# A two-layer model on one core: gate nets in batches of 4, 2 and 2 beside the first layer prelude, C products of two tiles, B and C split through PSUM

**Trace summary.** One profiled execution on the slowest core, in us unless ns is written; L12 is line 12 of the kernel. 1 busy time (PEld: TensorE's weight loads), 2 busy tenths in 40 slices (PEclk: granted clock), 3 DMA queues, 4 the chain that ended last, 5 costly groups with the idle time before them and its releaser, 6 DMA issues.

```text
span 2879.2 us, 29672 instructions
## 1 busy us (share of the span) xinstructions
PE 1872.8 (65%) x8176; PEld 926.4 (32%) x8176; DVE 1759.5 (61%) x3777; ACT 1389.7 (48%) x2788; POOL 1488.0 (52%) x1460
## 2 busy tenths in 40 slices
PE   5312511999999987898577778355555666555564
PEld 3211300566666554555343332111111111111110
DVE  4402600574645664665535422398999999989998
ACT  3102200454544443534349966565556666655553
POOL 0575377001214453540547500477778878778785
PEclk9655755999999998998778989666676777766667
DMA  9811121366667654663111000444545544445542
GB/s 384 301 46 39 33 74 46 92 180 180 191 173 201 172 158 132 176 180 99 37 29 31 22 0 1 102 110 116 125 111 117 133 116 111 105 115 119 123 116 56
DMA packets 216538, 334.74 MB, mean 116 GB/s; under 512 B 28594, under 2 KB 102324, under 8 KB 215860
## 3 DMA queue, kind: packets, MB, share of 16 engines
q1 hardware_dynamic: 199988, 299.25, 38.2%
q0 software_dynamic: 16384, 33.59, 4.2%
HBM read 221.05 MB, written 111.68 MB: 116 GB/s over the span
## 4 chain that ended last, share of the span: by engine, by line
PE 36%; DVE 19%; ACT 16%; issue 11%; another core or an unknown queue 9%; POOL 8%; DMA 1%; SPq 0%; POOLq 0%; ACTq 0%; DVEq 0%
DVE db L1403 8%; PE pm L947 5%; ACT L106 4%; PE pa L725 4%; PE pm L936 3%; PE pa L746 3%; PE po L765 3%; POOL db L1469 2%; PE pm L1135 2%; PE pb L754 2%; PE pm L1247 2%; PE pb L922 2%; ACT pa L1384 2%; PE pa L773 2%
## 5 line engine op out<-in xcount | busy, mean ns | idle before, releaser
L1403 DVE TENSOR_TENSOR_SCAN db<-pa,db 128x512 f32<-128x512 f32 x512 | 620.0, 1213 | 116.3 <-POOL db L1469 67.6
L1469 POOL TENSOR_TENSOR db<-dur,bb 128x1024 f32<-128x1024 f32 x256 | 600.5, 2371 | 144.4 <-PE pb L1306 118.6
L1384 ACT ACTIVATE pa<-dlr,an 128x510 f32<-128x510 f32 x512 | 345.8, 684 | 398.2 <-DVE db L1403 377.7
L876 POOL TENSOR_SCALAR pr<-pr,rcp 128x128 f32<-128x128 f32 x320 | 145.7, 467 | 560.1 <-DVE rcp L861 557.2
L852 DVE CUSTOM_DVE_ANT_0 sm<-pa,rw_front 128x128 f32<-128x128 f32 (+1 forms) x512 | 161.8, 353 | 396.4 <-remote 179.5
L692 POOL DMA_INDIRECT x_disp<-xt,idx x256 | 247.3, 966 | 210.9 <-DVE p L672 149.7
L991 POOL DMA_INDIRECT yg<-y_disp,idx x256 | 253.6, 991 | 185.0 <-DMA y_disp<-yb 95.5
L829 ACT ACTIVATE pr<-sm,nbi 128x128 f32<-128x128 f32 (+1 forms) x512 | 228.4, 447 | 225.0 <-DVE nbi L852 167.1
L754 PE MATMUL pb<-rw_all,pr 128*128 128x128 f32 x768 | 139.7, 294 | 206.1 <-DVE ptt L846 78.2
L106 ACT ACT_TABLE_LOAD x155 | 198.9, 1283 | 86.4 <-PE pm L1247 32.1
L799 ACT ACTIVATE kt<-pa 128x512 f32<-128x512 f32 x128 | 76.3, 596 | 292.8 <-remote 135.0
(11 more groups left out here) (242 smaller groups left out, 3530.0 us busy)
## 6 DMA issues: line engine op xcount, KB each, us to landing
wb<-in_wexp SPq DMA_DIRECT2D x576, 96.0 KB
x_disp<-yb SPq DMA_DIRECT2D x8, 4608.0 KB, 30.2
xb<-x_disp SPq DMA_DIRECT2D x144, 256.0 KB
y_disp<-yb SPq DMA_DIRECT2D x144, 256.0 KB
bb<-bc_scratch SPq DMA_DIRECT2D x128, 256.0 KB
dlr<-d_scratch SPq DMA_DIRECT2D x128, 256.0 KB, 7.0
dur<-d_scratch SPq DMA_DIRECT2D x128, 256.0 KB, 10.0
d_scratch<-dl SPq DMA_DIRECT2D x16, 512.0 KB, 2.8
```

The costliest lines, as they stand in the source:

```text
L1384: e.e.activation(decay(a).rearrange("p (b l) -> p b l", b=2)[:, :, 1:256], DLR[:, h % 2, i % 4, :].rearrange("p (b l) -> p b l", b=2)[:, : ...
L1403: e.e.tensor_tensor_scan(hk(a), decay(a), hk(a), 0.0, ALU.mult, ALU.add).then_inc(s_scan, 1)
L1469: e.e.tensor_tensor(DB[:, b % ND, :, :], DUR[:, h % 2, 2 * (b % 2):2 * (b % 2) + 2, :], BB[:, b // 2 % 4, :].rearrange("p (o l) -> p o l", ...
```

**Old kernel.**

- median of 3 runs: 2878.56 us (2874.83 to 2887.95)
- the profiled execution: 2881.22 us, span 2879.2 us
- TensorE busy: 1872.8 us (65%)
- VectorE busy: 1759.5 us (61%)
- GpSimd busy: 1488.0 us (52%)
- ScalarE busy: 1389.7 us (48%)

**Task.**

```python
    def _L0_attn_ref(x, W_Q, W_K, W_V, W_O):
        ...
        q = jnp.einsum('ahe,bce->bach', W_Q, x)
        ...
        attn = jax.nn.softmax(masked / np.float32(np.sqrt(D_HEAD)), axis=-1)
        z = jnp.einsum('bacC,baCh->bach', attn, v)
        out = jnp.einsum('aeh,bach->bce', W_O, z)
        return out
    def _L0_ffn_ref(hidden_states, router_w, expert_bias, w_gate, w_down, w_gate_shared, w_down_shared):
        ...
        top_w, top_idx = jax.lax.top_k(probs, TOP_K)
        ...
        h1 = jax.nn.silu(jnp.einsum('th,eih->eti', x, w_gate))
        h1w = h1 * combine.T[:, :, None]
        routed = jnp.einsum('eti,ehi->th', h1w, w_down)
        shared = jax.nn.silu(x @ w_gate_shared.T) @ w_down_shared.T
        return (routed + shared).reshape(B, S, H)
    def _L1_attn_ref(x, in_proj_w, conv_w, conv_b, x_proj_w, dt_w, dt_b, A_log, D_p, out_proj_w, norm_w):
        ...
        def _selective_scan(deltaA, deltaBx, C):

            def step(h, inp):
                dA, dBx, c = inp
                h = dA * h + dBx
                y = jnp.einsum('ben,bn->be', h, c)
                return (h, y)
            h0 = jnp.zeros((deltaA.shape[0], ED, N), dtype=deltaA.dtype)
            _, ys = lax.scan(step, h0, (jnp.moveaxis(deltaA, 1, 0), jnp.moveaxis(deltaBx, 1, 0), jnp.moveaxis(C, 1, 0)))
            return jnp.moveaxis(ys, 0, 1)

        def _mamba_block(xn, p):
            in_w, cw, cb, xp_w, dtw, dtb, A_log, Dp, out_w = p
            xz = jnp.einsum('bld,ed->ble', xn, in_w)
            xi, z = jnp.split(xz, 2, axis=-1)
            xc = _depthwise_causal_conv(jnp.swapaxes(xi, 1, 2), cw, cb)
            u = jax.nn.silu(jnp.swapaxes(xc, 1, 2))
            dbc = jnp.einsum('ble,re->blr', u, xp_w)
            d_r, Bm, Cm = jnp.split(dbc, [R, R + N], axis=-1)
            delta = jax.nn.softplus(jnp.einsum('blr,er->ble', d_r, dtw) + dtb)
            A = -jnp.exp(A_log)
            deltaA = jnp.exp(delta[..., None] * A)
            deltaBx = delta[..., None] * Bm[:, :, None, :] * u[..., None]
            y = _selective_scan(deltaA, deltaBx, Cm)
            y = y + Dp * u
            y = y * jax.nn.silu(z)
            return jnp.einsum('ble,de->bld', y, out_w)
        h = x
        for i in range(NL):
            p = (in_proj_w[i], conv_w[i], conv_b[i], x_proj_w[i], dt_w[i], dt_b[i], A_log[i], D_p[i], out_proj_w[i])
            h = _mamba_block(_rmsnorm(h, norm_w[i]), p) + h
        return h
    def _L1_ffn_ref(x, cn_w1, cn_b1, cn_w2, cn_b2, cn_w3, cn_b3, cn_w4, cn_b4, gc_w1, gc_b1, gc_w2, gc_b2, gc_w3, gc_b3, adaptive_range):
        ...
        def _coupling_net(h, w1, b1, w2, b2, w3, b3, w4, b4):
            h = _gelu(h @ w1 + b1)
            h = _gelu(h @ w2 + b2)
            h = _gelu(h @ w3 + b3)
            return jax.nn.sigmoid(h @ w4 + b4)
        ...
        def _twist(x):
            o_r, o_i, p_r, p_i = jnp.split(x, 4, axis=-1)
            return jnp.concatenate([p_r, -p_i, -o_r, o_i], axis=-1)
        global_context = x.mean(axis=1, keepdims=True)
        gf = _global_net(global_context, gc_w1, gc_b1, gc_w2, gc_b2, gc_w3, gc_b3)
        out = x
        for _ in range(NUM_CYCLES):
            tf = _coupling_net(out, cn_w1, cn_b1, cn_w2, cn_b2, cn_w3, cn_b3, cn_w4, cn_b4)
            combined = 0.7 * gf + 0.3 * tf
            coupling = BASE_COUPLING + adaptive_range * (combined - 0.5) * 2.0
            out = out + coupling * _twist(out)
        return out
    x = L0_attn_x
    xn = _layernorm(x, axis=-1)
    s = _L0_attn_ref(xn, L0_attn_W_Q, L0_attn_W_K, L0_attn_W_V, L0_attn_W_O)
    g = _silu(_L0_ffn_ref(xn, L0_ffn_router_w, L0_ffn_expert_bias, L0_ffn_w_gate, L0_ffn_w_down, L0_ffn_w_gate_shared, L0_ffn_w_down_shared))
    x = x + s * g
    xn = _layernorm(x, axis=-1)
    s = _L1_attn_ref(xn, L1_attn_in_proj_w, L1_attn_conv_w, L1_attn_conv_b, L1_attn_x_proj_w, L1_attn_dt_w, L1_attn_dt_b, L1_attn_A_log, L1_attn_D_p, L1_attn_out_proj_w, L1_attn_norm_w)
    g = _silu(_L1_ffn_ref(xn, L1_ffn_cn_w1, L1_ffn_cn_b1, L1_ffn_cn_w2, L1_ffn_cn_b2, L1_ffn_cn_w3, L1_ffn_cn_b3, L1_ffn_cn_w4, L1_ffn_cn_b4, L1_ffn_gc_w1, L1_ffn_gc_b1, L1_ffn_gc_w2, L1_ffn_gc_b2, L1_ffn_gc_w3, L1_ffn_gc_b3, L1_ffn_adaptive_range))
    x = x + s * g
    return x
```

**Change tried.** The gate network runs in three batches: tiles 0 to 3, 4 and 5, 6 and 7; the last uses the PSUM tiles `PB[0]` and `MB` in place of `FB` and `MB`. The layers' position `T0` moves from 11 to 8.5803, beside the last batch: the first prelude waits for the second batch (`s_gm` of 6) and for all of `X2A`, the drives for all eight gates. VectorE multiplies two tiles by C in one instruction of 128x1024 once both are scanned. The remainders of the B and C split, before a subtraction on GpSimd (`R1`) and one on VectorE (`dve_pre`), are made by products with the identity and its negative in PSUM, copied by ScalarE; the two halves of the delta product now follow each other in `PO`. The rest of the prelude takes later positions; many positions in `PL` are new. The diff, cut:

```diff
-T0 = NG + 3
...
- "net": [7.2386, 8.4094],
- "nets": [0.06, 0.0472],
...
+ "net": [7.254, 7.9318, 8.626],
+ "nets": [0.033, 0.022, 0.0312],
...
+ "layers": 8.5803}
...
-            BB, DB = lb("bb", [128, 4, N]), lb("db", [128, ND, 2, N])
-            TR, TW, TV = (lb(n, [128, 2, N]) for n in ("tr", "tw", "tv"))
+            BB = lb("bb", [128, 4, N])
+            TR, TW = (lb(n, [128, 2, N]) for n in ("tr", "tw"))
+
+            DB, TV = lb("db", [128, ND, 2, N]), lb("tv", [128, 2, N])
...
-            BCF, R1 = lb("bcf", [96, N]), lb("r1", [96, N])
+            BCF = lb("bcf", [96, N])
...
-        def net(j):
-            return (FB, MB)[j % 2]
+        NETS = ((0, 1, 2, 3), (4, 5), (6, 7))
+
+        def net(h, j):
+            return ((FB, MB), (FB, MB), (PB[0], MB))[h][j % 2]
...
-            for h in range(NG // 4):
+            for h, gs in enumerate(NETS):
+                n = len(gs)
...
                 if s == 0:
-                    e.wait_ge(s_gm, NG)
+                    e.wait_ge(s_gm, NETS[2][0])
                 e.wait_ge(s_rsq, s + 1)
...
+                    e.wait_ge(s_cs, s)
...
-                    yield at_pre(s, 0.33 + 0.03 * k)
+                    yield at_pre(s, 0.33 + 0.07 * k)
                     if k == 0:
                         e.wait_ge(s_sz, 2 * s + 2)
                     else:
-                        e.wait_ge(s_bc, s + 1)
+                        e.wait_ge(s_ab, 2 * s + 1)
                     for kk in range(2):
-                        m = e.e.matmul((PO, FB)[k][:, :], DTM[:, li, kk, 128 * k:128 * k + 128], U[:, s % 2, kk, :],
+                        m = e.e.matmul(PO[:, :], DTM[:, li, kk, 128 * k:128 * k + 128], U[:, s % 2, kk, :],
                                        start=kk == 0, stop=kk == 1)
                     m.then_inc(s_dtm, 1)
 
+
+        def pe_parts(e):
+            for s in range(NST):
+                yield at_pre(s, 0.375)
+                e.wait_ge(s_neg, 1)
+                e.wait_ge(s_bc, s + 1)
+                e.e.matmul(FB[0:96, :], w("ident")[0:96, 0:96], BCF[:, :], start=True, stop=False)
+                e.e.matmul(FB[0:96, :], TRI[0:96, 0:96], BC3[:, s % 2, :], start=False, stop=True).then_inc(s_r1, 1)
+                yield at_pre(s, 0.45)
+                e.wait_ge(s_r2, s + 1)
+                e.e.matmul(FB[64:96, :], w("ident")[64:96, 64:96], BCF[64:96, :], start=True, stop=False)
+                e.e.matmul(FB[64:96, :], TRI[64:96, 64:96], BC3[64:96, s % 2, :], start=False, stop=True).then_inc(s_r1, 1)
...
                     e.wait_ge(s_cs, h // 2 + 1)
-                    e.wait_ge(s_cm, 4 * (i - 1))
+                    e.wait_ge(s_cm, 2 * (i - 1))
...
                 else:
-                    e.wait_ge(s_x2, g + 1)
+                    e.wait_ge(s_x2, max(g + 1, NG))
...
-                    yield at_pre(s, 0.365 + 0.02 * k)
+                    yield at_pre(s, 0.365 + 0.07 * k)
                     bias = w("dtb")[:, 2 * li + k:2 * li + k + 1]
                     e.wait_ge(s_dtm, 2 * s + k + 1)
                     e.wait_ge(s_du, s)
                     e.wait_ge(s_sdl, 16 * s)
-                    e.e.activation(TR[:, k, :], (PO, FB)[k][:, :], ACT.Relu, bias=bias)
-                    e.e.activation(DL[:, k, :], (PO, FB)[k][:, :], ACT.Abs, bias=bias).then_inc(s_ab, 1)
-                yield at_pre(s, 0.4)
-                e.wait_ge(s_r1, s + 1)
-                for q in (32, 64):
-                    m = e.e.activation(BC3[q:q + 32, s % 2, :], R1[q:q + 32, :], ACT.Identity)
-                m.then_inc(s_r2, 1)
-                yield at_pre(s, 0.41)
...
+        def act_parts(e):
+            for s in range(NST):
+                yield at_pre(s, 0.4)
+                e.wait_ge(s_r1, 2 * s + 1)
+                for q in (32, 64):
+                    e.e.activation(BC3[q:q + 32, s % 2, :], FB[q:q + 32, :], ACT.Identity)
+                e.e.activation(BCF[64:96, :], FB[64:96, :], ACT.Identity).then_inc(s_r2, 1)
+                yield at_pre(s, 0.49)
+                e.wait_ge(s_r1, 2 * s + 2)
+                e.e.activation(BC3[64:96, s % 2, :], FB[64:96, :], ACT.Identity).then_inc(s_cs, 1)
...
-            yield T0 - 0.01
-            e.wait_ge(s_gm, NG)
+            yield T0 - 0.1
+            e.wait_ge(s_x2, NG)
+            e.wait_ge(s_idx, NG)
+            e.e.tensor_scalar(TRI[:, :], w("ident"), -1.0, None, ALU.mult).then_inc(s_neg, 1)
...
-                    if s < NST and i > 0:
+                    if s < NST and i > 0 and i % 2 == 0:
                         e.wait_ge(s_scan, a)
                         e.wait_ge(s_c, (a - 1) // 4 + 1)
-                        e.e.tensor_tensor(hk(a - 1), hk(a - 1), cb((a - 1) // 4), ALU.mult).then_inc(s_cm, 1)
+                        db = DB[:, (a - 1) // 2 % ND, :, :]
+                        e.e.tensor_tensor(db, db, cb((a - 1) // 4).rearrange("p (o l) -> p o l", o=1).to_broadcast([128, 2, N]),
+                                          ALU.mult).then_inc(s_cm, 1)
...
-        def dve_pre(e):
-            for s in range(NST):
-                yield at_pre(s, 0.7)
-                e.wait_ge(s_r2, s + 1)
-                e.e.tensor_tensor(BC3[64:96, s % 2, :], R1[64:96, :], BC3[64:96, s % 2, :], ALU.subtract).then_inc(s_cs, 1)
...
-                yield at_pre(s, 0.37)
-                e.wait_ge(s_bf, s + 1)
-                e.wait_ge(s_bc, s + 1)
-                e.e.tensor_tensor(R1[:, :], BCF[:, :], BC3[:, s % 2, :], ALU.subtract).then_inc(s_r1, 1)
-                yield at_pre(s, 0.48)
+                yield at_pre(s, 0.54)
...
                     yield at_scan(s, 2 * i - 6.2)
+                    e.wait_ge(s_gm, NG)
...
```

More of the change, by code:

```diff
@@ L45 @@
  "after": 14,
[L46 to L50, removed]
- "net": [7.2386, 8.4094],
- "nets": [0.06, 0.0472],
+ "back": [7.0971, 7.4008, 7.7, 8.32],
+ "pick0": 3.9523,
+ "picks": 3.5607,
+ "pick1": 6.8433,
+ "picks1": 0.286,
+ "net": [7.254, 7.9318, 8.626],
+ "nets": [0.033, 0.022, 0.0312],
  "qload": 2.0072,
- "qcopy": 0.3332,
+ "qcopy": 0.3388,
  "qgate": 0.7265,
- "qtanh": 1.2815,
+ "qtanh": 1.24,
  "qstt": 1.3089,
  "qdown": 1.7248,
[L59 to L80, removed]
- "norm": 0.0142,
[L82 to L86, removed]
+ "qyb": 1.9952,
+ "qout": 2.9559,
+ "sum": 10.2625,
+ "b_sg": 0.2346,
+ "b_sth": 0.3487,
+ "b_hs": 0.4885,
+ "b_cb": 0.5693,
+ "b_th": 0.596,
+ "b_gs": 0.6812,
+ "b_m": 0.7236,
+ "b_c": 0.8738,
+ "b_sq": 0.8133,
+ "b_v": 0.7532,
+ "b_ln": 0.8408,
+ "b_x": 0.5511,
+ "u_ex": 0.8316,
+ "u_pt": -0.8329,
+ "u_sm": 0.4629,
+ "u_pn": 0.0342,
+ "u_k": -2.0874,
+ "u_kc": -1.7624,
+ "norm0": 0.0249,
+ "norm": 0.0142,
+ "normu": 0.0137,
+ "routeA": [0.0993, 0.0292],
+ "routeB": [0.598, 0.051],
+ "placeA": [0.277, 0.016],
+ "placeB": [0.825, 0.016],
  "unit0": 0.4143,
- "PG": [0, 0, 1, 1, 1, 1, 0, 1]}
+ "PG": [0, 0, 1, 1, 1, 1, 0, 1],
+ "layers": 8.5803}
 class Engine:
@@ L267, in build @@
         s_bb = [sem(f"bb_in{i}") for i in range(4)]
+        s_neg = sem("minus_one")
         s_sdl, s_sdu = sem("dl_out"), sem("du_out")
@@ L332, in at_pick @@
                     PL["pick1"] + PL["picks1"] * (t / 4 - NH2 + j / TOP / 4))
+        T0 = PL["layers"]
         def at_net(h, i):
@@ L1095, in nfo @@
         def nfo(h, cyc, j):
-            return 24 * h + 8 * cyc + 2 * j + 2
+            return 6 * NETS[h][0] + 2 * len(NETS[h]) * cyc + 2 * j + 2
         def pe_net(e):
-            for h in range(NG // 4):
+            for h, gs in enumerate(NETS):
+                n = len(gs)
                 for i, (name, lo) in enumerate((("gw1", 0), ("gw2", 2), ("gw3", 4))):
-                    for j in range(4):
-                        yield at_net(h, i + j / 4)
+                    for j, g in enumerate(gs):
+                        yield at_net(h, i + j / n)
@@ L1104, in pe_net @@
                         if i == 0:
-                            e.wait_ge(s_gc, 2 * (4 * h + j) + 2)
+                            e.wait_ge(s_gc, 2 * g + 2)
                             e.wait_ge(s_qm, NQ)
                             e.wait_ge(s_qy, NQ)
-                            e.wait_ge(s_fo, 24 * h)
+                            e.wait_ge(s_fo, 6 * gs[0])
                         else:
-                            e.wait_ge(s_ga, 12 * h + 4 * (i - 1) + j + 1)
+                            e.wait_ge(s_ga, ngc(h, i - 1, j))
@@ L1111, in pe_net @@
                         if i or j > 1:
-                            e.wait_ge(s_ga, 12 * h + 4 * i + j - 1)
-                        e.e.matmul(net(j)[:, 0:2], w(name), GC[j][:, lo:lo + 2], start=True, stop=True).then_inc(s_gg, 1)
+                            e.wait_ge(s_ga, ngc(h, i, j) - 2)
+                        e.e.matmul(net(h, j)[:, 0:2], w(name), GC[j][:, lo:lo + 2], start=True, stop=True).then_inc(s_gg, 1)
                 for cyc in range(3):
                     for i in range(5):
-                        for j in range(4):
-                            src = FO[j] if cyc else of(X2A, 4 * h + j)
```

(74 more changed lines are left out.)

42 lines of the change are left out of this document (23 added, 19 removed).

**Outcome.** Change in run time: +2.0%.

The kernel became slower: 2936.89 us (median of 8 runs, 2932.12 to 2940.31) against 2876.96 us before (8 runs), ratio 1.0204, 95% interval 1.0186 to 1.0221. The profiled execution's span is 2939.6 us.

The account below looks back on a forecast made before the run. The prediction took VectorE to bound the layers, 62.2 us of work in stages of 64.9 us. Savings of 62 us in the layers and 20 us ahead of them, 82 us off the 2879.2 us span, gave 2797 us, range 2755 to 2838.

Parts of the forecast that it names:

- The extra work lies beside VectorE, and the waits stay about the same: Layers: added TensorE and ScalarE work runs beside VectorE; waits in front of scans stay near 74 us over fifteen stages.
- VectorE sets the pace: Layers: VectorE's work of 62.2 us nearly fills each stage of 64.9 us.
- The 62 us of work saved in the layers: Layers: two-tile products save 1.6 us a stage, the removed subtraction 2.3; 3.9 a stage, 62 us over sixteen.
- The front: Ahead of the layers: nearly all 73 us of the last gate nets go, some 35 and 18 given back; 20 stay.
- the 35 us: Attention, 1440 to 1690 us: some 35 us given back because ScalarE, already spending 83 us on table loads, pays.
- The rival that was named: Longer prelude holds back scans as much as VectorE gains, table loads stretch attention: about 2900 us; chance of slower 0.03.

**Why the prediction was wrong.**

The main cause of the loss is a loop of waits through GpSimd's order of work, which the change made the limit of a stage. The next stage's input is scaled on GpSimd behind the current stage's first two drives; these wait for the load of delta*u; that waits for the whole prelude. The change made the prelude 7.8 us longer from the scaled input to the delta*u step (36.1 to 43.9 us, medians), and the loop then took 70.3 us a stage (median; 70.6 in one stage added up part by part) where a stage had taken 62.8 to 65.9 us. In each of the stages GpSimd stood about 10 us for the load (142.0 us in 14 waits). With nothing moved but the scaling, ahead of these two drives, the changed kernel took 2836.9 us and not 2936.9; with nothing but GpSimd's last four prelude steps put back to back (and their transfers with them), 2836.9 us as well; with both, 2822.1 us (the kernel before took 2877.0 us beside the first of these times, 2881.1 beside the next two, 2891.8 beside the last). So the same 100 us were taken away twice by different means, and did not add up.

- **"The extra work lies beside VectorE, and the waits stay about the same": the step that failed.** It was judged engine by engine, by busy time, and busy time was right: no engine was full. Not asked was which instruction stands behind which wait in an in-order stream. VectorE's waits rose by 41 us in front of scans (74.3 to 115.1 us) and by some 76 us in front of the product with the gate, which waits for TensorE's sums (3.8 to 80.1 us), in stretches of 970 and 1,000 us; TensorE in turn had stood up to 10.4 us a stage in front of the products with the scaled input.
- **"VectorE sets the pace": wrong.** The sum of 62.2 us of work in a stage of 64.9 us suggested it. But with the two-tile products alone, the kernel before took 2879.9 us against 2881.1 us (ratio 1.0002, 0.9982 to 1.0022), though each pair of products fell from 1.32 to 1.19 us; and with GpSimd's last four prelude steps spaced out, drives between them, and VectorE's work untouched, it took 2847.4 us beside 2891.8, ratio 0.9856. The pace came at least in part from the supply of drives: VectorE's waits for them, 33.0 us in front of scans in 970 us, were gone with the spacing. The Trainium skill, "Perfetto Trace Analysis", section "Identifying the Most-Contended Engine", says to optimise the engine with the highest occupancy first. Here VectorE was busy in 92% of a stretch of the scan part (348.35 of 379 us) and less work on it alone gave nothing; this case does not bear the rule out.
- **The 62 us of work saved in the layers: the size right, the gain not.** The product saved 0.12 us a pair where 0.1 was estimated, and the subtraction of 2.26 us left VectorE. It went into waiting. Where the loop is opened by the scaling moved ahead or by the steps back to back, the layers take 1007 and 1008 us from first scan to last against 1028.5 us before; with both, 977.8, so 51 of the forecast 62 us appear. Which part of the change gives them is not shown: the two-tile products alone gave nothing in the kernel before, the subtraction was not taken away alone, and the spacing of the four steps gave 40 us in the kernel before (988.8) with no work saved.
- **The front: right in size, the reason for one term not.** Forecast was a gain of 73 us by moving the last nets, less 35 in the attention and 18 in the shared prelude, 20 in all. The attention's output products ended 36 us later (1722.6 against 1686.2 us), the first prelude took 81 us from its norm to the second drive where it took 65, and scans could start 22.6 us earlier. But the 35 us were charged to ScalarE and its table loads, and these fell from 83.3 to 69.1 us in the stretch from 1440 to 1690 us. On the chain of waits from 1440 us to the attention's end they stand at 55.5 us before and 56.7 after, while TensorE's products of the gate nets went from 22.4 to 42.9 us there. So more than half of the 36 us is the cost of another engine than the one named, and the sum came out by luck.
- **The rival that was named came true in its first half.** The longer prelude on in-order engines holding back the scans, with table loads stretching the attention, was put at about 2900 us; it was 2937, with the table loads some 1 us longer on the chain to the attention's end. The chance of 0.03 was far too small: the chain of waits before the change already went through the prelude and GpSimd in every stage, and only 25% of the chain over five stages was VectorE's scans and products (21.7 and 3.7%).

What stays open: how much the 2.4 us ahead of GpSimd's four steps (second delta product, copies of the split) would cost by themselves; the split was not undone alone. Spacing the steps hurt only behind the longer prelude; behind the old one it gave 1.4%, and two things were read from the trace there and not varied: the shorter way to the first step (26.8 us in place of 28.7), which goes with TensorE's first products with the scaled input at 3.7 us in most stages, and the faster loads (16.1 us from the end of the delta*u step to the first drive, 19.4 in the changed kernel).

**What to carry to other kernels.**

When several in-order engines hand work around, add up the loop and not only the engines: start at an instruction, go on through what it feeds until the same instruction of the next stage, and compare the sum with the stage. Here 36.1 us to the delta*u step in the kernel before, 2.4 for it, 19.4 for its store and loads (as the changed kernel shows them) and 4.6 for two drives make 62.5 us in a stage of some 64.7 us: there was no room for 7.8 us more, and 70.3 us is what the sum becomes (70.3 measured, median). Look for an instruction that stands in its stream behind a wait which it does not need itself; moving it ahead was worth 100 us here, and nothing as long as the loop was not the limit.

**What the runs showed of the hardware.**

TensorE's clock is part of the loop. In one stage of the changed kernel (from 2026.9 us on) TensorE had been busy for 0.83 of 10 us ahead of the first eight products with the scaled input, and began them at the lower of its two clock levels (0.50 of full speed, 1.2 GHz); by 2035 us it was at 1.00. TensorE's busy time and granted clock by stretch (us, busy, clock, DMA share, GB/s):

```profile
2018.00:2028.00 10.00, 0.83 (x5) 0.50 0.24 69
2028.00:2032.00 4.00, 3.78 (x5) 0.50 0.84 157
...
2035.00:2040.00 5.00, 5.00 (x18) 1.00 1.01 202
```

The same eight products in the kernel before with GpSimd's four last prelude steps spaced out, where TensorE had been busy for 5.86 of the 10 us ahead, ran at 2.4 GHz:

```profile
2084.00:2094.00 10.00, 5.86 (x19) 0.57 0.33 96
2094.50:2098.20 3.70, 3.67 (x12) 1.00 0.81 185
```

They took 6.68 us in the first and 3.70 us in the second. The waiting need not be the reason: in one stage of the kernel before TensorE had been busy for 5.56 of the 10 us ahead, and these products too began at 0.50 and took 5.80 us. But their time is part of the loop, and in the kernel before the stages' way from the scaled input to the first of GpSimd's four last steps differs by just that: 26.9 us with 3.70, 28.8 with 5.80.

The 32x512 subtraction of the kernel before, with both operands in SBUF, took 2.26 us on VectorE on average, where a 128x512 product with one operand in PSUM took 0.66 us. The average hides two cases. In the first stage, with GpSimd idle, it took 0.68 us; beside GpSimd's drives it took 2.69:

```profile
1803.68 0.68 DVE L1427 TENSOR_TENSOR bc<-r,bc 32x512 bf16<-32x512 f32 x1 [27.69 <-ACT bc L1356]
...
2077.73 2.69 DVE L1427 TENSOR_TENSOR bc<-r,bc 32x512 bf16<-32x512 f32 x1
```

In the second case a drive had begun at 2077.52 us and ended at 2079.87; the subtraction ended 0.55 us after it, at 2080.42, and the next drive, on record from 2079.81 us, took 2.81 us where its neighbours took 2.35. In the kernel before with GpSimd's last four prelude steps spaced out, the subtraction once began 0.04 us before GpSimd's delta*u step: it took 0.68 us, and that step 2.86 in place of 2.35. So the one that began later waited for the other. The Trainium skill, "SBUF — State Buffer", section "SBUF: two separate sides", says that a VectorE instruction with two SBUF inputs and a GpSimd instruction that reads SBUF hold one port pair in turn, each for its whole length. The trace agrees with it by the times above.
